# One transpose fewer per image, a group norm's arithmetic moved onto PSUM operands, and a bias add moved from VectorE to GpSimd

## What was changed

There are four edits.

1. The third transpose goes. The second block then holds channels 64 to 127 in rows 0 to 63 and channels 128 to 191 in rows 64 to 127. The second subtraction of `low` reads rows 64 to 127 and writes its low part over rows 0 to 63 of the tail, instead of rows 64 to 127. The mask of the second norm is changed on the host to fit.
2. The first norm's means alone are copied out of PSUM; the square takes the mean from PSUM and from the copy, and the subtraction reads the mean of squares in PSUM. These three operations now stand together in slot 6, where the copy stood alone; the bounding of the variance moves from slot 8 to slot 7.
3. `carry2` becomes `v2 + b2` as a plain addition on GpSimd, and VectorE's addition becomes `0.5 * carry2 + sum`, one operation with a PSUM operand as before. GpSimd forms the carry of the next image, at the start of its iteration for the slots 0 to 3, and behind its sums of tiles for the slots 4 to 8.
4. ScalarE no longer halves `b2`.

```diff
-                nc.tensor.transpose(misc_ps[:, P:2 * P], x1[:, 0, C - P:C], ident[:])
-                nc.tensor.transpose(misc_ps[0:TAIL, P:2 * P], x1[:, 0, P:C], ident[:]).then_inc(x1T_written, 1)
+                nc.tensor.transpose(misc_ps[:, P:2 * P], x1[:, 0, C - P:C], ident[:]).then_inc(x1T_written, 1)
...
-                    nc.scalar.activation(half_b2[:], half_b2[:], ACT.Identity, scale=0.5)
...
-                nc.vector.tensor_copy(gstat1[:], gn1_out.rearrange("p (g k) -> p g k", g=2))\
-                    .then_inc(gn1_read, 1)
-
-            def mean_square1(i):
-                dve.wait_ge(gn1_read, i + 1)
-                land("square1", nc.vector.tensor_tensor(square1[:], gstat1[:, :, 0], gstat1[:, :, 0], ALU.mult))
+                means = gn1_out.rearrange("p (g k) -> p g k", g=2)[:, :, 0]
+                land("gmean1", nc.vector.tensor_copy(gmean1[:], means))
+
+            def mean_square1():
+                need("gmean1")
+                means = gn1_out.rearrange("p (g k) -> p g k", g=2)[:, :, 0]
+                land("square1", nc.vector.tensor_tensor(square1[:], means, gmean1[:], ALU.mult))
 
             def minus_variance1():
                 need("square1")
-                land("var1", nc.vector.scalar_tensor_tensor(var1[:], gstat1[:, :, 1], -GN_EPS, square1[:], ALU.add,
-                                                            ALU.add))
-
-            def bounded_variance1():
-                need("var1")
+                nc.vector.scalar_tensor_tensor(var1[:], gn1_out.rearrange("p (g k) -> p g k", g=2)[:, :, 1], -GN_EPS,
+                                               square1[:], ALU.add, ALU.add).then_inc(gn1_read, 1)
+
+            def bounded_variance1(i):
+                dve.wait_ge(gn1_read, i + 1)
                 nc.vector.tensor_scalar(var1[:], var1[:], -1.0, GN_EPS, ALU.mult, ALU.max).then_inc(var1_ready, 1)
...
-                nc.vector.tensor_tensor(x1n[TAIL:P, 1, cols], values[TAIL:P, 1, cols],
-                                        x1n[TAIL:P, 1, cols].bitcast(F32), ALU.subtract).then_inc(lo_ready, 1)
+                nc.vector.tensor_tensor(x1n[0:P - TAIL, 1, cols], values[P - TAIL:P, 1, cols],
+                                        x1n[P - TAIL:P, 1, cols].bitcast(F32), ALU.subtract).then_inc(lo_ready, 1)
...
-            def second_carry(q, n):
-
-                need("v2")
-                if groups[q][0] + n == 0:
-
-                    dve.wait_ge(halved, 1)
-                land("carry2", nc.vector.scalar_tensor_tensor(carry2[:], v2[:], 0.5, half_b2[:], ALU.mult, ALU.add))
-
             def second_potentials(q, n):
                 t = groups[q][0] + n
-                need("carry2")
+                dve.wait_ge(carry2_ready, t + 1)
                 dve.wait_ge(lif2_done, t + 1)
-                nc.vector.tensor_tensor(u2[:], lif_ps[:, 0:C], carry2[:], ALU.add).then_inc(y_read, 1)
+                nc.vector.scalar_tensor_tensor(u2[:], carry2[:], 0.5, lif_ps[:, 0:C], ALU.mult, ALU.add)\
+                    .then_inc(y_read, 1)
...
-                land("v2", nc.vector.scalar_tensor_tensor(v2[:], u2[:], 1.0, u2[:], ALU.is_lt, ALU.mult))
+                nc.vector.scalar_tensor_tensor(v2[:], u2[:], 1.0, u2[:], ALU.is_lt, ALU.mult).then_inc(v2_ready, 1)
...
                         if slot == 6:
                             read_groups1(i + 2)
+                            mean_square1()
+                            minus_variance1()
                         elif slot == 7:
-                            mean_square1(i + 2)
-                    if norm:
-                        if slot == 7:
-                            minus_variance1()
-                        elif slot == 8:
-                            bounded_variance1()
+                            bounded_variance1(i + 2)
...
-                nc.gpsimd.tensor_tensor(shift1[:], gstat1[:, :, 0], rstd1[:], ALU.mult).then_inc(rstd1_ready, 1)
+                nc.gpsimd.tensor_tensor(shift1[:], gmean1[:], rstd1[:], ALU.mult).then_inc(rstd1_ready, 1)
...
+            def second_carry(t):
+                if t == 0:
+                    pool.wait_ge(second_in, 16 * SECOND_LOADS)
+                else:
+                    pool.wait_ge(v2_ready, t)
+                nc.gpsimd.tensor_tensor(carry2[:], v2[:], b2_rows[:], ALU.add).then_inc(carry2_ready, 1)
+
+            def second_carries(i, slots):
+                for slot in slots:
+                    for q, n in plan["second"].get((i, slot), []):
+                        if groups[q][0] + n + 1 < T:
+                            second_carry(groups[q][0] + n + 1)
+
             for i in range(-2, ITERATIONS):
+                if i == 4:
+                    second_carry(0)
+                second_carries(i, range(0, 4))
                 if 0 <= i - 2 < T:
                     inverse_root2(i - 2)
                 if 0 <= i < T:
                     mix(i)
                 if 0 <= i - 1 < T:
                     sums_of_tiles(i - 1)
+                second_carries(i, range(4, SLOTS))
                 if i + 2 < T:
                     inverse_root1(i + 2)
...
-    mask[C:] = mask[P:C]
+    mask[P:] = mask[C - P:C].copy()
```

More of the change, by code:

```diff
@@ L141, in spiking_moe_kernel @@
         w2_parts = sb("w2_parts", [P, M, 2, C], F32R)
-        half_b2 = sb("half_b2", [P, C])
+        b2_rows = sb("b2_rows", [P, C])
         xT = [sb(f"xT{r}", [CUT + 1, 2, S]) for r in range(COL_RING)]
@@ L148, in spiking_moe_kernel @@
         stat1 = sb("stat1", [CUT, 2, 2])
-        gstat1 = sb("gstat1", [CUT, 2, 2])
+        gmean1 = sb("gmean1", [CUT, 2])
         square1 = sb("square1", [CUT, 2])
@@ L264, in spiking_moe_kernel @@
         y_read = sem("y_read")
+        v2_ready = sem("v2_ready")
+        carry2_ready = sem("carry2_ready")
         result_ready = sem("result_ready")
@@ L312, in _ @@
                 (half_b1[:], b1.rearrange("(m p) -> p m", p=P)),
-                (half_b2[:], b2.rearrange("(a c) -> a c", a=1).to_broadcast([P, C])),
+                (b2_rows[:], b2.rearrange("(a c) -> a c", a=1).to_broadcast([P, C])),
             ):
@@ L872, in _ @@
                     chains = plan["chain"].get((i, slot), [])
-                    for piece in seconds:
-                        second_carry(*piece)
                     for piece in chains:
```

## The computation

```
x = x + moe(group_norm(x))            # per pixel: fc1 -> gelu -> weight of the expert -> fc2, top 2 of 4 experts
x = x + spiking(group_norm(x))        # v starts at 0 and is carried from image to image

def spiking(x):                       # t = 0..31 are the images
    h  = x @ W1.T + b1                # 192 -> 768
    s1 = lif(h)
    y  = s1 @ W2.T + b2               # 768 -> 192
    return lif(y)

def lif(x):
    for t: u = (v + x[t]) / 2 ; spike = u >= 1 ; v = u * (u < 1)
```

## The kernel as it stood

| what | value |
|---|---|
| time, 3 runs | median 576.67 us (574.81 to 628.64) |
| profiled execution's own time | 573.29 us |
| its span, slowest core (8 cores) | 571.4 us (568.4 to 571.4) |
| TensorE matmul busy | 554.4 us, 97%, 3850 instructions |
| VectorE busy | 516.2 us, 90%, 1699 instructions |
| ScalarE busy | 368.2 us, 64%, 929 instructions |
| GpSimd busy | 317.4 us, 56%, 496 instructions |
| chain that ended last | TensorE 91%, issue 4%, VectorE, ScalarE and GpSimd 1% each |

### Profiler output for the unedited kernel

How to read it: one execution, slowest core, us unless ns; L and a number is a source line. 1 busy time by engine, 2 the same in 40 slices (tenths; PEclk the granted TensorE clock), 3 DMA queues, 4 the chain that set the end, 5 groups by cost and what they waited for, 6 DMA issues and landing times.

```text
span 571.4 us, 12333 instructions; the slowest of 8 cores (568.4 to 571.4 us)
## 1 busy us (share of the span) xinstructions
PE 554.4 (97%) x3850; PEld 543.6 (95%) x3850; DVE 516.2 (90%) x1699; ACT 368.2 (64%) x929; POOL 317.4 (56%) x496
## 2 busy tenths in 40 slices
PE   7998999999999999999999999999999999999995
PEld 6888999999999999999999999999999999999895
DVE  4777699999999999999999999999999999979776
ACT  2578775757767675766767576776757677674641
POOL 4357664566755455675545567654556765455620
PEclk8999899999999999999999999999999999999998
DMA  8933133434133343413234331323434232121000
GB/s 193 290 116 111 39 109 112 124 112 123 42 105 94 111 126 112 125 48 108 83 111 126 112 124 60 104 75 111 124 112 126 77 91 72 56 70 64 9 8 21
DMA packets 15852, 56.18 MB, mean 98 GB/s; under 512 B 2759, under 2 KB 8268, under 8 KB 12812
## 3 DMA queue, kind: packets, MB, share of 16 engines
q1 hardware_dynamic: 15788, 55.40, 32.8%
HBM read 52.25 MB, written 3.15 MB: 97 GB/s over the span
## 4 chain that ended last, share of the span: by engine, by line
PE 91%; issue 4%; DVE 1%; ACT 1%; POOL 1%; POOLq 1%; DVEq 0%
PE f_ps L385 16%; PE f_ps L386 15%; PE f_ps L345 14%; PE f_ps L347 14%; PE lif_ps L431 9%; PE lif_ps L449 8%; PE t_ps L371 5%; PE t_ps L372 5%; PE misc_ps L396 2%; PE f_ps L431 2%; PE misc_ps L405 1%; PE misc_ps L406 1%; PE misc_ps L407 1%; POOL mixed L987 1%; POOLq L947 1%
## 5 line engine op out<-in xcount | busy, mean ns | idle before, releaser
L987 POOL TENSOR_TENSOR mixed<-gelu,mixed 128x192 f32<-128x192 f32 x256 | 138.4, 573 | 19.8 <-DVE mixed L806 19.8
L345 PE MATMUL f_ps<-fc_w,xT 96*128 96x196 f32 x512 | 128.1, 331 | 3.7 <-ACT gelu L521 3.7
L385 PE MATMUL f_ps<-fc_main,hT_main 128*128 128x192 f32 x512 | 129.1, 333 | 0.7 <-DVE x L819 0.3
L971 POOL TENSOR_TENSOR rstd<-var,minus_half 128x2 f32<-128x2 f32 x32 | 22.4, 700 | 190.0 <-DVE var L737 190.0
L347 PE MATMUL f_ps<-fc_w,xT 97*128 97x196 f32 x512 | 127.6, 330 | 0.0
L386 PE MATMUL f_ps<-fc_tail,hT_tail 68*128 68x192 f32 x512 | 125.2, 325 | 0.0
L345 PEld LDWEIGHTS f_ps<-fc_w,xT 96*128 96x128 f32 x512 | 89.4, 190 | 4.6 <-ACT gelu L521 4.6
L347 PEld LDWEIGHTS f_ps<-fc_w,xT 97*128 97x128 f32 x512 | 91.5, 190 | 0.0
L386 PEld LDWEIGHTS f_ps<-fc_tail,hT_tail 68*128 68x128 f32 x512 | 90.4, 190 | 0.0
L385 PEld LDWEIGHTS f_ps<-fc_main,hT_main 128*128 128x128 f32 x512 | 83.7, 190 | 4.0 <-issue 3.4
L819 DVE TENSOR_TENSOR x<-f_ps,xs 128x384 f32<-128x384 f32 x128 | 70.3, 549 | 18.1 <-PE f_ps L386 18.1
(11 more groups left out here) (106 smaller groups left out, 1135.9 us busy)
## 6 DMA issues: line engine op xcount, KB each, us to landing
xs<-x_rows SPq DMA_DIRECT2D x32, 768.0 KB, 6.0
xT<-x_cols SPq DMA_DIRECT2D x31, 768.0 KB, 8.2
out<-result SPq DMA_DIRECT2D x32, 96.0 KB, 5.9
xT<-x_cols SPq DMA_DIRECT2D x2, 384.0 KB, 6.0
w_raw<-w_t SPq DMA_DIRECT2D x1, 576.0 KB, 16.6
u<-w_t SPq DMA_DIRECT2D x1, 384.0 KB, 14.6
u<-w_t SPq DMA_DIRECT2D x2, 192.0 KB, 15.8
fc_w<-fc_cat SPq DMA_DIRECT2D x2, 73.5 KB
```

Of the source, the lines that this page charges most:

```text
L345: nc.tensor.matmul(f1_out[p % 2][:, a, :], cols[0:CUT, 0, tile], fc1_w[0:CUT, 0, :], start=True, stop=False)
L385: nc.tensor.matmul(f2_out[p % 2][:, a, :], hT_main[:, tile], fc2_main[:], start=True, stop=False)
L987: last = nc.gpsimd.tensor_tensor(mixed[i % 2][:, j, 0:C].rearrange("p (e u) -> p e u", e=E), gelu[i % 2][:, j, :].rearrange("p (e u) -> p ...
```

## A guess before measuring

The prediction took TensorE to bound the kernel where the change acts: a base of about 575.5 us less 3.5 us for the transposes gave 572.0 us, 0.6% faster, with a range of 569.0 to 575.5 us.

## Timing with the edit

| what | before | after |
|---|---|---|
| time, median | 575.74 us (4 runs, 574.79 to 628.64) | 566.88 us (4 runs, 566.09 to 567.47) |
| profiled execution's own time | 573.29 us | 566.78 us |
| its span, slowest core (8 cores) | 571.4 us (568.4 to 571.4) | 565.0 us (560.4 to 565.0) |
| VectorE / GpSimd busy | 516.2 / 317.4 us | 503.8 / 333.7 us |

A forecast was written before the change was run, and what follows sets the result against it.

The forecast's parts named there:

- TensorE is busy 100 us of 100, so only what leaves its stream shortens the middle: In the middle stretches, TensorE's matmuls are busy 99.98 and 100.00 us of 100; VectorE's relief by itself brings little.
- A transpose takes 0.11 us, and 32 of them are 3.5 us on the path: One transpose per image leaves TensorE's stream: 0.11 us each, 3.5 us over 32 images, nearly all on the path.
- VectorE's relief isn't seen in the time: VectorE loses the carry, 32 x 355 ns = 11.4 us; this becomes slack under TensorE, with no gain in time.
- The norm's three operations bring 0.1 us of new waits per image and no gain: The norm's three small operations wait for one another: 0.1 us of new waits per image, less than the carry frees.
- GpSimd has room for an addition of about 0.61 us: GpSimd, 41% idle, gains an add of 128x192: about 0.61 us, 19.5 us over 32 images.
- The feared stall on the other side: GpSimd's adds hinder VectorE or reach it late; 0.2 us over 32 images passes to TensorE, 6.4 us, so 578.5 us.

## Looking back

### Why the prediction was wrong

The main cause of the outcome is that moving the carry (`v2 + b2`, formed once per image) off VectorE ended two short waits of TensorE in every second iteration, 0.39 us per two images. With the move alone the time of two images fell from 33.19 to 32.80 us and the time of the kernel by 0.7% (ratio 0.9934, 0.9912 to 0.9956); with one transpose per image less alone the ratio was 0.9992 (0.9979 to 1.0005); with both the ratio is 0.9872, against 0.9862 for the whole change. The forecast took off 3.5 us for the transposes and nothing for VectorE's relief; 8.9 us were measured.

Step by step:

- **TensorE is busy 100 us of 100, so only what leaves its stream shortens the middle: this step failed.** The matmul records overlap (0.27 us long, 0.11 us apart), and so they cover a gap of 0.14 to 0.25 us. The weight loads have the gaps: their share was 98.2 us of 100 before and is 99.4 after, and the list of waits of the kernel before had 13 waits of 3.4 us in all at fc2, the experts' second matmul, and 13 of 2.4 us at the first spiking layer. The Trainium skill, Perfetto Trace Analysis, section "Identifying the Most-Contended Engine", says that matmul busy time is no good measure of how near TensorE is to its limit, and names the share of the peak that the matmuls' work reaches and the weight loads' share instead; on the weight loads the traces agree, with 98.2 where the matmul row says 100.0.
- **A transpose takes 0.11 us, and 32 of them are 3.5 us on the path: the size held, the place did not.** A transpose does take 0.11 us of the stream. But both transposes of two images lie ahead of a point that VectorE or GpSimd sets, and taken out alone they made the time of two images 0.04 us shorter instead of 0.22, while the waits of the weight loads grew from 5.8 to 8.1 us. With the carry moved too they gave 0.17 us; the rest stood again as idle time (0.08 us) ahead of the spiking layer's first weight load.
- **VectorE's relief isn't seen in the time: this failed, and it is the larger half.** VectorE's share of 96.6% is an average; between slot 6 of one iteration and the first residual addition of the next it ran 15.96 us of 16.10, and TensorE's fc2 waits for that addition. The carry of slot 1 stands in this stretch. Put back alone into the finished kernel, it made two images 0.39 us longer. The carry of slot 6 stands behind that addition; put back alone it made them 0.18 us longer, by another way: a small multiplication on GpSimd lasted 0.42 instead of 0.19 us, and GpSimd's products and sums, the low part that VectorE forms for the spiking layer and that layer's matmuls follow from there. That the wait came back is measured; this chain is read from the traces.
- **The norm's three operations bring 0.1 us of new waits per image and no gain: right in the outcome, not in the way.** The waits between them are 0.03 us each. But the square and the subtraction fell from 417 and 413 to 155 ns, which the prediction did not foresee, and VectorE spent about half of that again in other operations. Alone they gave a ratio of 0.9990 (0.9971 to 1.0009), and 0.08 us per two images in the middle of the kernel; on top of the other edits they gave 0.05 us.
- **GpSimd has room for an addition of about 0.61 us: right.** It takes 0.621 us, 19.9 us in all, and no engine has a wait for it in the list of waits. The feared stall on the other side did not come.

### What to carry to other kernels

When TensorE looks full, compare the distances between its starts, or read the weight loads' waits, before concluding that the other engines don't matter: here two gaps, 0.25 and 0.14 us in every second iteration, were worth more than the two transposes of 0.11 us that were removed. An engine at 97% can be at 99% in the stretch that matters (15.96 us of 16.10 here), and an instruction there can be worth its whole length on the path (0.35 us of carry brought 0.39 us back), while the same instruction elsewhere is worth something else (0.18 us here). Work taken from TensorE ahead of such a point comes back as waiting, so free the engine that sets the point first.

### What the hardware showed

In this kernel VectorE and GpSimd hold each other up where VectorE's instruction has two inputs in SBUF and GpSimd reads SBUF beside it. On operands of 96x2, VectorE's multiplication takes 417 ns on average when both inputs are in SBUF (first row, before) and 155 ns when one is in PSUM (second row, after):

```profile
L689 DVE TENSOR_TENSOR square<-gstat 96x2 f32<-96x2 f32 x32 | 13.3, 417 | 0.1
...
L690 DVE TENSOR_TENSOR square<-f_ps,gmean 96x2 f32<-96x2 f32 x32 | 5.0, 155 | 1.1
```

Its record before lasts until GpSimd's running product ends (233.12 + 0.50 = 233.62):

```profile
233.12 0.50 POOL L987 TENSOR_TENSOR mixed<-gelu,mixed 128x192 f32<-128x192 f32 x1
...
233.18 0.45 DVE L689 TENSOR_TENSOR square<-gstat 96x2 f32<-96x2 f32 x1
```

It works the other way round too: GpSimd's multiplication of 128x2 lasts 0.19 us by itself, and 0.42 us in some of the periods in which VectorE's carry, with two inputs in SBUF, begins 0.02 us behind its start. In the others it keeps its 0.19 us and the product behind it is held up (0.59 instead of 0.51 us, at 197.61 us on core 1 of the kernel before). On the other side, the residual addition, with one input in PSUM, takes 531 to 560 ns in all of its 128 instances of the kernel before, whatever runs beside it. The Trainium skill, SBUF — State Buffer, section "Who interferes with whom", says that a VectorE instruction with two SBUF inputs contends with a GpSimd instruction that reads SBUF, and that one with at most one SBUF input, outside the 2-port modes, does not. These records agree with both halves. So a small VectorE operation with two SBUF inputs can last as long as what runs on GpSimd beside it, and what is gained by shortening it can be taken up again by the operations behind it: of the 16.5 us that the square and the subtraction gave up when they alone were changed, other operations of VectorE took 8.5.
